# A new group's tokens turned by VectorE and DRAM instead of by TensorE, with the first layernorm and the tail reordered

### What does this kernel compute?

```python
xn = layernorm(x)                       # x is 8 x 512 x 512, over the last axis, eps 1e-5
q, k, v = (einsum('bpd,hde->bphe', xn, W) + b for W, b in (Q, K, V))   # 16 heads of 128
scores = einsum('bqhe,bkhe->bhqk', q, k) / sqrt(128), causal, softmax
z = einsum('bkhe,bhqk->bqhe', v, attn)
s = einsum('bqhe,hed->bqd', z, W_O) + b_O
x_scale = amax(xn) / (448 * 0.8)        # fp8 quantise and dequantise of xn and of the weight
g = silu(einsum('bsd,od->bso', dq(xn), dq(ffn_weight)) + ffn_bias)
return x + s * g
```

### What was edited?

The two pairs ahead of a group border, in their second and fourth units, normalise two token tiles each, transpose them in 32 x 32 blocks into `xres` (two VectorE instructions of 128 x 512), and have SyncE store them to DRAM and load them back into `xn` in four pieces. At the border ScalarE and VectorE split from `xn`, and TensorE has no transposes for the second, third and fourth groups. The loops over these pairs are unrolled. In the first group the quantising steps move to other units. The first batch is loaded in four pieces and normalised in one chain of four tiles instead of two chains of two. In the tail, two output products move behind the weighing of V, GpSimd's sums wait for the last-but-one `pT_lo`, and two of the four last additions go from VectorE to GpSimd.

```diff
@@ -147,13 +148,22 @@
         o_ps = [psum(f"o_ps{i}", 512) for i in range(2)]
         qk_ps = [q_ps, k_ps]
         last_o_ps = [*o_ps, q_ps, k_ps]
+        x_staging = xres[:].rearrange("p s d -> p (s d)").rearrange("p (q t k c) -> p q t k c", q=QB, t=2, k=KT)
+
+        def staged_x(b, t):
+
+            half = xn[:, b * TT + t // 2 * 2:b * TT + t // 2 * 2 + 2, :].rearrange("p s d -> p (s d)")
+            return half.rearrange("p (a t k c) -> p t a k c", a=QB, t=2, k=KT)[:, t % 2]
+
         z_blocks = z_ps[:].rearrange("p (i a c) -> p a i c", a=QB, c=B)
         ffn_turned_ps = [ps[:].bitcast(BF16).rearrange("p (k o) -> p k o", k=2) for ps in (k_ps, z_ps)]
 
 
         x_loaded = [sem(f"x_loaded{b}") for b in range(GB)]
+        first_loaded = [sem(f"first_loaded{t}") for t in range(TT)]
+        x_staged, x_stored, x_back = sem("x_staged"), sem("x_stored"), sem("x_back")
...
@@ -223,6 +239,16 @@
         def group_count(n):
 
             return (n >> 3) * GT
+
+        def stage_of(n):
+
+            return (n // HP + 1, n % HP - (HP - 3)) if n % HP >= HP - 3 else None
+
+        def staged_half(stage, k, place, twice):
+
+            if stage is None or (k, place) not in ((1, "before k" if twice else "after z"), (3, "before k")):
+                return None
+            return stage[0], stage[1], k // 2
 
         def ffn_tile(n, k, early, twice, last):
 
...
@@ -234,7 +260,14 @@
 
         def quantise_steps(n, k, place, early, twice, last):
 
-            if early or twice or last:
+            if twice:
+                at = {(0, "after z"): (1, range(0, 4)), (0, "after v"): (1, range(4, 6)),
+                      (1, "after z"): (3, range(0, 4)), (2, "after z"): (3, range(4, 6))}
+                if (k, place) not in at:
+                    return None
+                unit, steps = at[k, place]
+                return ffn_tile(n, unit, early, twice, last), steps
+            if early or last:
                 tile = ffn_tile(n, k + 1, early, twice, last)
...
@@ -247,9 +280,8 @@
                 sp.dma_start(xn[:, b * TT:(b + 1) * TT, :], x_rows[:, ds(t0, TT), :]).then_inc(x_loaded[b], 16)
 
 
-            for half, loaded in ((0, first_half_loaded), (1, x_loaded[0])):
-                tiles = slice(2 * half, 2 * half + 2)
-                sp.dma_start(xn[:, tiles, :], x_rows[:, tiles, :]).then_inc(loaded, 16)
+            for t in range(TT):
+                sp.dma_start(xn[:, t, :], x_rows[:, t, :]).then_inc(first_loaded[t], 16)
 
             def load_v(h0):
...
@@ -278,11 +310,25 @@
                     rows = turned_rows.rearrange("(a k) (b c) -> k a b c", a=QB, b=QB)[:, :, b, :]
                     sp.dma_start(turned[b * B:(b + 1) * B].rearrange("p a x c -> p a (x c)"), rows).then_inc(turned_loaded, 16)
 
-            def pair(n, early=False, next_group=None, last=False):
+            def turn_x(group, b, half):
+
+                count = (group - 1) * 4 + b * 2 + half
+                sp.wait_ge(x_staged, count + 1)
+                sp.wait_ge(x_back, 16 * QB * count)
+                sp.dma_start(x_staged_rows, xres[:].rearrange("p s d -> p (s d)")).then_inc(x_stored, 16)
+                sp.wait_ge(x_stored, 16 * count + 16)
+                for q in range(QB):
+                    rows = x_staged_rows.rearrange("(a k) (b c) -> k a b c", a=QB, b=QB)[:, :, q, :]
+                    tiles = xn[q * B:(q + 1) * B, b * TT + 2 * half:b * TT + 2 * half + 2, :]
+                    sp.dma_start(tiles.rearrange("p s d -> p (s d)"), rows).then_inc(x_back, 16)
+
+            def pair(n, early=False, next_group=None, last=False, stage=None):
                 coming = [held(sp, head(n + 1, h)) for h in range(2)]
...
@@ -306,7 +352,7 @@
                     if early and k % 2 == 1 and STAT_CHUNKS * n + 2 + k // 2 < CHUNKS:
                         load_chunk(STAT_CHUNKS * n + 2 + k // 2)
                     if next_group is not None and k == 3:
-                        sp.wait_ge(x_turned, next_group * GT + GT)
+                        sp.wait_ge(xT_lo_done, next_group * GT + GT)
                         for b in range(GB):
                             load_x(b, (next_group * GT + GT if next_group < GROUPS - 1 else TILES - GT) + b * TT)
 
...
@@ -466,7 +518,7 @@
                                                        ffn_q8[:, ot * D + kt * P:ot * D + (kt + 1) * P], ident_b)
                     last.then_inc(ffn_turned, 1)
 
-            def pair(n, early=False, twice=False, next_group=None, last=False):
+            def pair(n, early=False, twice=False, next_group=None, last=False, stage=None):
                 first = early and n == 0
                 for k in range(4):
                     u = n * 4 + k
@@ -485,6 +537,8 @@
                         nb, nh = ((k + 1) % 4) // 2, (k + 1) % 2
                         if k == 3:
                             pe.wait_ge(wqk_lo_done, n * 2 + 3)
+                            if next_group is not None:
+                                pe.wait_ge(xT_lo_done, next_group * GT + TT)
                         if k == 0:
                             pe.wait_ge(wqk_lo_done, n * 2 + 2)
 
@@ -495,8 +549,6 @@
 
                         if k == 2:
                             pe.wait_ge(wo_lo_done, n + 1)
-                            if next_group is not None:
-                                pe.wait_ge(xT_lo_done, next_group * GT + TT)
                         count = n * 8 + (k - 2) * 2
                         z_unit = u - 1 if h == 0 else u - 2
                         pe.wait_ge(z_lo_done, z_unit + 1)
@@ -516,11 +568,6 @@
                     if not (first and k == 0):
                         owner, pb, ph = (n, (k - 1) // 2, (k - 1) % 2) if k > 0 else (n - 1, 1, 1)
                         weigh_v(u - 1, pb, ph, owner * 4 + 2 * pb + 2)
-                    if next_group is not None and h == 1:
-                        base = next_group * GT + b * TT
-                        pe.wait_ge(acc_done, n * 8 + 2 * k - 2)
-                        for t in range(2):
-                            front(b, t, base + t + 1)
                     if not (last and k >= 2):
 
                         if k == 2:
@@ -528,12 +575,9 @@
                         if k == 0:
                             pe.wait_ge(xT_lo_done, group_count(n) + GT)
                         if k == 2 and next_group is not None:
-                            pe.wait_ge(xT_lo_done, next_group * GT + TT)
+                            pe.wait_ge(xT_lo_done, next_group * GT + 2)
                         pe.wait_ge(qk_lo_done, u * 2 + 3)
                         project_v(1 if k < 2 else 0, h)
-                    if next_group is not None and h == 1:
-                        for t in range(2, TT):
-                            front(b, t, base + t + 1)
                     if h == 0 and not (first and k == 0):
                         out_tiles()
 
...
@@ -549,11 +593,12 @@
                                wo_hi[:, h, :], wo_lo[:, h, :], h == 0, h == 1)
 
             pe.wait_ge(z_lo_done, 4 * n - 1)
-            for t in (2, 3, 0, 1):
-                if t < 2:
-                    pe.wait_ge(acc_done, n * 8 - 5 + t)
+            for t in (2, 3):
                 project_last_out(t, 0)
             weigh_v(4 * n - 1, 1, 1, (n - 1) * 4 + 4)
+            for t in range(2):
+                pe.wait_ge(acc_done, n * 8 - 5 + t)
+                project_last_out(t, 0)
             for t in range(TT):
                 pe.wait_ge(z_lo_done, 4 * n + t // 2)
                 project_last_out(t, 1).then_inc(o_made, 1)
...
@@ -578,6 +623,16 @@
                 tokens = slice(b * SEQ + t * P, b * SEQ + (t + 1) * P)
                 nc.scalar.activation(xT_hi[:, :, tokens], o_ps[t % 2][:].rearrange("p (k c) -> p k c", k=KT),
                                      ACT.Copy).then_inc(xT_hi_done, 1)
+
+            def split_staged_x(group, b, tiles):
+
+                if b == 0:
+                    act.wait_ge(qk_made, group * (HP * 8) - 4)
+                act.wait_ge(quant_step, (group * HP - 1) * 6 + b)
+                act.wait_ge(x_back, (group - 1) * (16 * QB * 4) + (b + 1) * (16 * QB * 2))
+                for t in tiles:
+                    tokens = xT_hi[:, :, b * SEQ + t * P:b * SEQ + (t + 1) * P].rearrange("p k (a c) -> p a k c", a=QB)
+                    nc.scalar.activation(tokens, staged_x(b, t), ACT.Copy).then_inc(xT_hi_done, 1)
 
...
@@ -609,16 +664,15 @@
                 act.wait_ge(half_y_done, tile + 1)
                 nc.scalar.activation(tanh_y, half_y, ACT.Tanh).then_inc(tanh_done, 1)
 
-            square_roots(1, slice(0, 2))
+            square_roots(1, slice(0, TT))
             split_wqk(0, 0)
-            square_roots(2, slice(2, TT))
             for t in range(2):
...
@@ -676,18 +730,17 @@
                     if k == 3 and not last:
                         act.wait_ge(qk_made, u * 2 + 2)
                         split_wqk(1, n + 1)
+                    if next_group is not None and k in (1, 3):
```

(140 more changed lines are left out.)

1 line of the change is left out of this document (removed).

### What does the profiler show before the change?

How to read it: one execution, slowest core, us unless ns; L and a number is a source line. 1 busy time by engine, 2 the same in 40 slices (tenths; PEclk the granted TensorE clock), 3 DMA queues, 4 the chain that set the end, 5 groups by cost and what they waited for, 6 DMA issues and landing times.

```text
span 1974.4 us, 34607 instructions
## 1 busy us (share of the span) xinstructions
PE 1950.1 (99%) x10824; PEld 1696.9 (86%) x10824; DVE 1448.7 (73%) x3398; ACT 1286.2 (65%) x2976; POOL 420.3 (21%) x245
## 2 busy tenths in 40 slices
PE   8999999999999999999999999999999999999997
PEld 7888888888888888888888888888888888888886
DVE  6888877777776767766877667677687776676776
ACT  4777756666666666666666666666666666666664
POOL 1111112211531111122251121111235112211113
PEclk9999999999999999999999999999999999999999
DMA  6655354443754344444465543444447444434432
GB/s 187 179 138 164 102 179 136 111 113 102 237 163 123 106 120 126 122 135 121 118 213 153 136 123 101 122 128 122 136 125 214 129 137 134 124 101 120 130 102 96
DMA packets 215214, 267.86 MB, mean 136 GB/s; under 512 B 14496, under 2 KB 177872, under 8 KB 215120
## 3 DMA queue, kind: packets, MB, share of 16 engines
q1 hardware_dynamic: 210960, 253.05, 45.2%
q0 software_dynamic: 4160, 13.63, 2.1%
HBM read 175.01 MB, written 91.62 MB: 135 GB/s over the span
## 4 chain that ended last, share of the span: by engine, by line
PE 95%; DVE 3%; ACT 1%; issue 1%; DMA 1%; SPq 0%; DVEq 0%; POOL 0%; ACTq 0%
PE q_ps L351 12%; PE q_ps L353 12%; PE q_ps L352 12%; PE o_ps L353 6%; PE o_ps L351 6%; PE k_ps L351 6%; PE k_ps L352 6%; PE k_ps L353 6%; PE o_ps L352 6%; PE z_ps L351 4%; PE z_ps L353 3%; PE z_ps L352 3%; PE scores_ps L351 3%; PE scores_ps L352 3%; PE scores_ps L353 3%; PE k_ps L428 1%
## 5 line engine op out<-in xcount | busy, mean ns | idle before, releaser
L655 ACT ACTIVATE probs<-probs,least 128x128 f32<-128x128 f32 (+3 forms) x512 | 283.5, 556 | 244.5 <-DVE least L1105 242.5
L351 PE MATMUL q_ps<-wv_hi,xT_hi 128*128 128x256 f32 x1016 | 297.7, 293 | 1.0 <-DVE q_lo L889 1.0
L353 PE MATMUL q_ps<-wv_hi,xT_lo 128*128 128x256 f32 x1016 | 287.5, 283 | 0.0
L352 PE MATMUL q_ps<-wv_lo,xT_hi 128*128 128x256 f32 x1016 | 287.3, 283 | 0.0
L732 POOL TENSOR_TENSOR wo_lo<-raw_qk,wo_hi 128x1024 fp32r<-128x1024 f32 x32 | 76.8, 2401 | 932.2 <-ACT wo_hi L574 905.9
L732 POOL TENSOR_TENSOR wqk_lo<-raw_qk,wqk_hi 128x1024 fp32r<-128x1024 f32 x64 | 161.9, 2529 | 505.6 <-ACT wqk_hi L566 495.2
L1064 DVE TENSOR_TENSOR pT_lo<-turned,pT_hi 128x512 fp32r<-128x512 f32 x254 | 189.5, 778 | 80.9 <-ACT pT_hi L637 80.8
L671 ACT ACTIVATE probs<-probs,rowinv 128x128 f32<-128x128 f32 (+3 forms) x512 | 245.9, 560 | 0.7 <-DVE rowinv L1115 0.7
L1084 DVE STREAM_TRANSPOSE turned<-probs 128x128 f32<-128x128 f32 x762 | 236.2, 370 | 0.0
L1105 DVE CUSTOM_DVE_ANT_0 probs<-scores_ps,mask 128x128 f32<-128x128 f32 (+3 forms) x512 | 224.0, 487 | 6.7
L351 PE MATMUL q_ps<-xT_hi,wqk_hi 128*128 128x512 f32 x512 | 206.6, 404 | 0.3 <-DVE v_lo L895 0.3
(11 more groups left out here) (153 smaller groups left out, 4508.7 us busy)
## 6 DMA issues: line engine op xcount, KB each, us to landing
turned_rows<-turned SPq DMA_DIRECT2D x127, 640.0 KB, 3.0
turned<-turned_rows SPq DMA_DIRECT2D x508, 160.0 KB, 3.4
raw_qk<-in_L_attn_W_Q_dram SPq DMA_DIRECT2D x64, 256.0 KB, 3.9
raw_qk<-in_L_attn_W_K_dram SPq DMA_DIRECT2D x64, 256.0 KB, 4.3
raw_v<-in_L_attn_W_V_dram SPq DMA_DIRECT2D x32, 512.0 KB, 5.1
raw_qk<-in_L_attn_W_O_dram SPq DMA_DIRECT2D x32, 512.0 KB, 4.8
xn<-in_L_attn_x_dram SPq DMA_DIRECT2D x9, 1024.0 KB, 9.4
gate<-in_L_attn_x_dram SPq DMA_DIRECT2D x6, 1024.0 KB, 8.4
```

The source lines that it names most:

```text
L351: nc.tensor.matmul(ps, left_hi, right_hi, start=first, stop=False, skip_group_check=True)
L352: nc.tensor.matmul(ps, left_hi, right_lo, start=False, stop=False, skip_group_check=True)
L353: return nc.tensor.matmul(ps, left_lo, right_hi, start=False, stop=last, skip_group_check=True)
L655: e = nc.scalar.activation(probs[:, cols], probs[:, cols], ACT.Exp, bias=least[:, i:i + 1], scale=-1.0, accum_out=rowsum[:, i:i + 1])
```

### How long did it take before?

| | before |
|---|---|
| median of 3 runs | 1978.41 us (1978.11 to 1982.43) |
| profiled execution, its own time | 1977.02 us, span 1974.4 us |
| TensorE busy | 1950.1 us (99%) |
| VectorE busy | 1448.7 us (73%) |
| ScalarE busy | 1286.2 us (65%) |
| GpSimd busy | 420.3 us (21%) |
| share of TensorE in the chain that ended last | 95% |
| 500 to 920 us: TensorE, VectorE, ScalarE busy | 420.00, 294.33, 275.60 us |
| 1930 to 1975 us: TensorE, VectorE busy | 32.61, 30.37 us |
| TensorE's longest waits | 3.6 us for `xT_lo` at the start, 2.8 us for `pT_lo` near the end |

### What was predicted before the run?

TensorE was taken to bound the kernel, busy in 420.00 of the 420 us from 500 to 920. The terms summed as 1978.4 - 12.4 - 1.6 - 3.7 + 4 = 1964.7 us; predicted was 1964.5 us, range 1959 to 1972 us.

### What happened to the run time?

The edit cost 1.3% of the run time.

The changed kernel takes 2006.2 us (2004.56 to 2007.84, 4 runs), the kernel before 1980.42 us (1978.11 to 1983.08, 4 runs): a ratio of 1.013, with a 95% interval of 1.0111 to 1.0148. It is 26 us slower.

What follows compares the result with a forecast made beforehand.

Steps and rivals of the forecast that it cites:

- the term for VectorE's new work: Twelve units with a stage of about 2.6 us on VectorE: 0.3 us of wait each, 4 us added in all.
- The transposes: Group borders: three groups no longer transpose 32 blocks on TensorE, 3 x 4.15 = 12.4 us off.
- The start: Kernel start: two layernorm chains become one, some 1.6 us of small linked steps go, 1.6 us off.
- The tail: Kernel end: pT_lo with GpSimd held back 1.4 us, two products about 1 us, two additions 1.3 us; together 3.7 us off.
- the two additions moved to GpSimd: Tail: two of the four last additions of 0.69 us leave VectorE's chain, 1.3 us off.
- The two products moved behind the weighing of V: Tail: they fill the wait for z_hi instead of standing ahead of it, about 1 us off.
- The named rival: Stages and first group's moved quantising steps make VectorE late by their whole length, about 1992 us; chance of slower 0.04.

### Why was the prediction wrong?

The prediction was 1964.5 us, with a range of 1959 to 1972, and faster at 0.92. Measured were 2006.2 us, 1.3% slower than before.

- **The main cause: VectorE's instructions standing still while GpSimd's run.** The change put quantising steps, normalising and the splitting of tokens where GpSimd works out the low parts of the weights or gates finished tiles. Quantising steps of 0.49 and 0.43 us took 2.51 and 2.44 us there, `v_lo` behind them came late, and TensorE's waits for `v_lo` rose from 0.3 to 29.0 us. With VectorE's instructions left as they were and only GpSimd's subtractions for W_O and W_V cut to 8 of 1024 columns, the changed kernel took 1977.4 us instead of 2006.2. The Trainium skill, "SBUF — State Buffer", section "Who interferes with whom", names such a lock, and the trace agrees.
- **The step that failed** is the term for VectorE's new work. It gave each of the twelve stages (two tiles normalised and transposed) 0.3 us of wait, 4 us in all, and put the reordered quantising and the splitting from `xn` at nothing. Measured were 8 us for the stages, 16 us for the quantising and 17 us at the group borders, 41 us against 4. It took every stage to stand ahead of `k_lo`; four of the twelve stand behind `z_lo`, and these four cost 2.0 us each. It asked how long VectorE's instructions are, and how much of a unit they fill, and not what GpSimd does beside them. The prediction had just used this very effect for the tail, where `pT_lo` took 3.12 us for two.
- **The reordered quantising was the largest cost.** It adds 16 us in pairs 4 to 6. Put into the kernel before by itself it gave 1998.9 us; taken out of the changed kernel it gave 1990.2 us. The first four steps of one of a pair's two tiles now run in the second unit, in which GpSimd does two subtractions of 2.4 to 2.6 us back to back.
- **The stages** cost 2.0 us in four pairs, 8 us. With the quantising order of before, the kernel took 1990.2 us; with these four stages moved some 4 us earlier in the same unit besides, ahead of `k_lo` and of GpSimd's subtractions, it took 1981.6 us, and the stages cost no more than 0.5 us in any pair.
- **The group borders** cost 16.6 us in the profiled execution, a term that the sum did not have. `xT_lo` now reads two operands in SBUF, and four of them took 7.5 us. With the quantising order of before, the stages moved and GpSimd's work at the borders cut to 8 columns, they took 2.6 us, and the kernel 1969.8 us instead of 1981.6. The size is the least certain of the three: executions of other kernels with the same instructions at the borders lost 16 to 21 us there.
- **The long waits cost more than their length**, as TensorE's clock fell to 1.2 GHz with them: in pairs 4 to 6 a wait of 3.6 to 3.8 us added 5.5 to 6.7 us. This is most of why TensorE, with 10.5 us of work less, was busy for 2.7 us more: its mean granted clock was 0.992 and not 0.998, which I estimate at some 12 of these 13 us (0.8% of 2003.7 us less 0.2% of 1974.4).
- **The transposes were worth 10.5 us**, six times 1.75, and not 12.4. The mechanism was right; the sum took the busy time of 16 transposes, 2.07 us, for what they take in TensorE's queue. In the chain of waits before, 8 of them move it by 0.87 us, so 16 by 1.75, since each run's modelled end overlaps the next matmul.
- **The start**, put at 1.6 us for one chain of layernorm in place of two, gave 0.4 us up to the first product of scores in the changed kernel and 0.2 to 1.0 us in five other kernels with the same start.
- **The tail**, put at 3.7 us, gave nothing. `pT_lo` did fall from 3.12 to 1.46 us, but the work held back on GpSimd then met the sums ahead of the last `z_lo`, TensorE waited 3.1 us for it, and its last twelve products ran at 0.43 us instead of 0.23. Letting GpSimd work without that wait gave 0.6 us in the trace and no difference in the time (1982.0 and 1981.6 us). There VectorE's last sum came 0.9 us sooner behind TensorE's last product, but the span's end 1.3 us later behind that sum, so the two additions moved to GpSimd gave nothing either. The two products moved behind the weighing of V were not tried by themselves.
- **The named rival**, VectorE late by the whole length of each stage at 1992 us, had the side right but the wrong cause: a stage of its full length costs 0.5 us at most where GpSimd is idle, and its sum had no figure for the quantising, the largest cost.
- **What stays open**: why 2.6 us are left behind the last border when GpSimd's work is cut short, why the cost of the borders varies with the execution, and what delays the end behind the last sum; none of these was tried.

### What carries over to other kernels?

When work moves to VectorE, or from one place of its queue to another, lay GpSimd's timeline beside the new place, and price an in-place scale or a sum of two SBUF tensors at the end of GpSimd's running instruction, not at its own length. A source in PSUM spared an instruction this: `xT_lo` took 0.68 to 0.69 us with one, and two of them took up to 5.14 us with both sources in SBUF. Where TensorE is busy all the time, a pause of 3.6 to 3.8 us cost 5.5 to 6.7 us, the clock included, and one of 1.75 us cost 2.0. To price work that leaves TensorE, take how far it moves the chain of waits, not the busy view.

### What was not expected of the hardware?

Two VectorE instructions in a row each waited for one of two GpSimd instructions in a row: 2.51 and 2.44 us for steps of 0.49 and 0.43 us. The gap of 0.07 us between GpSimd's two instructions let one of them through and not both. VectorE's 24 transposes of 128x512 took 0.66 to 0.71 us and were nowhere stretched, also not beside a subtraction of GpSimd (two from 865.99 us took 1.29 us, with GpSimd busy from 866.01 for 2.36 us). Most of the loss fell on VectorE: GpSimd's subtractions took 2.41 us in the median and 2.75 at most in the changed kernel, though one of its sums of 1.3 us took 1.93.
